# One fill per token tile behind its second scatter, and the second layer of the sixth chunk computed in the dispatch

## The chip, the cores and the metric

The kernel runs on one core of a Trainium2 chip. Its time is the device time of that core in microseconds (us). A core has TensorE (PE, matmuls; PEld are its weight loads), VectorE (DVE), ScalarE (ACT), GpSimd (POOL) and SyncE (SP), which run their own instruction streams and meet at semaphores. DMAs are issued by SP (plain ones) and by POOL (indirect ones, where each row goes to an address from a list).

## What is computed

An alignment step adds a context to x, and then a mixture of experts runs over the 4 x 1024 = 4096 tokens. What matters here is the second part, with 16 experts of which each token takes two, and a shared network of two layers for all tokens:

```python
    x = x + _L0_xattn_ref(ctx_1024, _layernorm(x, axis=-1))
    x = x + _L0_ffn_ref(_layernorm(x, axis=-1), ...)

        weights, idx = _gate(xf, gate_w, gate_b)            # two of 16 experts for each token
        combine = (jax.nn.one_hot(idx, E, dtype=xf.dtype) * weights[..., None]).sum(1)
        h1 = jnp.einsum('td,edi->tei', xf, We1) + be1
        h3 = jnp.einsum('td,edi->tei', xf, We3) + be3
        h = jax.nn.silu(h1) * h3
        yo = jnp.einsum('tei,eid->ted', h, We2) + be2
        y = jnp.einsum('te,ted->td', combine, yo)
        z = jax.nn.silu(xf @ ws1 + bs1) * (xf @ ws3 + bs3) @ ws2 + bs2
        return (y + z).reshape(shape)
```

DIM is 256, the inner size of an expert 128, that of the shared network 256.

## The kernel before

The tokens are 32 tiles of 128. Up to about 185 us of the trace the alignment is computed, which the change does not touch. After it the work has three stages.

**Dispatch.** In four groups of eight tiles (GT = 8) the gate picks two experts and two slots for each token, and for every tile ACT writes the normalised rows to stage. POOL then writes each tile twice to the table slot_rows in device memory, once for each of its two experts (w = 0, 1): an indirect DMA on line 594, "a scatter" below. It waits for routed, which DVE signals once a group when the slots are written (line 1445), and for staged, which ACT signals once a tile. Behind each scatter stand two fills of aa_row (line 600), a tile that nobody reads any more. Each fill waits for the one before it through the semaphore paced, so they take time on POOL and do nothing else:

```python
                    for k in range(2):
                        if T or w or k:
                            pool.wait_ge(paced, 4 * T + 2 * w + k)
                        pool.memset(aa_row[:, :], 0.0).then_inc(paced, 1)
```

Meanwhile PE, ACT and DVE compute the shared network. It is cut into eight chunks of 512 tokens, numbered 0 to 7. shared_h(g, m) is one half (m = 0, 1) of the first layer of chunk g (line 1011), ACT takes the silu of it (line 743), DVE multiplies (shared_act_half, line 1347), shared_z(g) is the second layer (lines 1031 and 1033), and shared_add(g) adds its result to xk (line 1361). With EARLY = 5 and AHEAD = 1, the chunks 0 to 5 have their first layer in the dispatch, and 0 to 4 also their second. The second layer of the sixth chunk, shared_z(5), waits in the tail.

**Expert pipeline.** SP fills gaps of slot_rows (line 466), loads the biases (line 469), waits until all fills and all 64 scatters have landed, and then loads the 79 slot tiles one by one into xs (line 474). A slot tile is transposed on PE (line 1103), goes through the first layer of its expert (line 1113) and the second (line 1123), and POOL scatters the result rows to the tensor results (line 607). DVE copies half of the expert's weights into w_now (line 1538) and ACT the other half. Each engine has its steps in an order of its own, the same for all slot tiles; the function pipeline runs them, 17 steps written out, then a loop of eight a turn, then the rest.

**Tail.** The result rows are loaded into back (line 501) when all result scatters have landed for the tokens concerned. ACT scales rows by the gate's weights (line 816), DVE adds them (combine, lines 1564 and 1568), and between them the shared network of the chunks 6 and 7 is computed. ys_far, the source of half of the result scatters, lies in the same memory as silu, so the first silu of the tail waits until they have landed. SP stores out (lines 511 and 514).

Of the kernel before, what the change touches and what calls it, by code (L numbers as in the profile page):

```python
# [40 lines left out]
GT = 8  # L41
LAG = 2
EARLY = 5
AHEAD = 1
CONSTS = 10


def build(nc, x, ctx, gate_w, gate_b, we1, be1, we2, be2, we3, be3, ws1, bs1, ws2, bs2, ws3, bs3, out):
# [343 lines left out]
    with nc.Block() as block:  # L392
# [127 lines left out]
        def _(pool):  # L520
# [69 lines left out]
            for T in range(TILES):  # L590
                pool.wait_ge(routed, T // GT + 1)
                pool.wait_ge(staged, T + 1)
                for w in range(2):
                    pool.indirect_dma_start(  # L594
                        out=slot_rows, out_offset=bass.IndirectOffsetOnAxis(ap=slot[:, w, T:T + 1], axis=0),
                        in_=stage[:, T, :], in_offset=None).then_inc(scattered[T % GT // (GT - LAG)], 16)
                    for k in range(2):
                        if T or w or k:
                            pool.wait_ge(paced, 4 * T + 2 * w + k)
                        pool.memset(aa_row[:, :], 0.0).then_inc(paced, 1)  # L600

# [17 lines left out]
        def _(act):  # L619
# [138 lines left out]
            for g in range(TILES // GT):  # L758
# [21 lines left out]
                squares(*range(n + 3, n + GT))  # L780
            for g in range(TILES // GT - 1, EARLY + AHEAD):
                for m in range(MS):
                    shared_silu_half(g, m)
# [51 lines left out]
        def _(pe):  # L835
# [251 lines left out]
            warm_up(4, psD[0])  # L1087
            for g in range(TILES // GT - 1, EARLY + AHEAD):
                shared_h(g, 0)
                shared_h(g, 1)  # L1090
                shared_z(g - 1)

            pe_expert = [pe.alloc_register(f"pe_expert{u}") for u in range(8)]
# [33 lines left out]
            pe.wait_ge(expert_weights_loaded, 112)  # L1127
            pe.wait_ge(act_ready, 2 * (EARLY + AHEAD))
            pipeline(pe, pe_step_of)
            shared_z(5)  # L1130
            shared_h(6, 0)
# [8 lines left out]
        def _(dve):  # L1140
# [374 lines left out]
            dve.tensor_scalar(landed[:, :], te[:, 0:8], -ROUND, 16.0, ALU.add, ALU.mult).then_inc(landed_ready, 1)  # L1515
            for g in range(TILES // GT, EARLY + AHEAD):
                shared_act_half(g, 0)
                shared_act_half(g, 1)
                shared_add(g - 1)

            dve_expert = [dve.alloc_register(f"dve_expert{u}") for u in range(8)]
# [60 lines left out]

            shared_add(5)
            dve.wait_ge(z_used, 12)
            combine(0, 0)
# [43 lines left out]
```

## Time and profile before

| | us |
|---|---|
| median of three runs | 506.53 (504.05 to 506.87) |
| the profiled execution | 504.6 |
| span of its trace | 502.6 |

The profile is of one execution; its span is 2.0 us less than its device time. Busy in it are PE 340.9 us (68% of the span), DVE 358.3, ACT 215.4 and POOL 177.0. These shares are means over stages that differ: what a change is worth in one is read from the stage. In a list of waits a row names the engine and tile that sat idle, and what ended the wait; "issue" is time without a releaser that the profile shows. In a timeline, rows stand in order of their start.

### The profile page before, as it was taken

The numbers are of one execution on the slowest core, as the hardware profiler recorded it, in microseconds if no ns is written. First come the engines' busy times: TensorE is split into PE (matmuls) and PEld (weight loads), VectorE is DVE, ScalarE is ACT, GpSimd is POOL, SyncE is SP. The second block draws the span as 40 slices with busy tenths as digits, with TensorE's granted clock in tenths as the row PEclk, the third lists the DMA queues.
The fourth block names the chain that finished last, engine by engine and source line by source line (L and its number), as shares of the span: only waits on it lengthen the run. The fifth ranks groups of instructions, "written<-read, shape, count | busy, mean of one in ns | idle before, by whom it ended". The sixth has DMA issues, their size and how long they took to land.

```text
span 502.6 us, 10965 instructions
## 1 busy us (share of the span) xinstructions
PE 340.9 (68%) x2360; PEld 260.6 (52%) x2361; DVE 358.3 (71%) x2007; ACT 215.4 (43%) x588; POOL 177.0 (35%) x310
## 2 busy tenths in 40 slices
PE   5851000009991687989999910899988988897974
PEld 4741000009991364455545600877878877776543
DVE  4958999999999559867986310466666666665687
ACT  3654100002218366785741100555555555553591
POOL 8000100000000000777777776154545545555200
PEclk9995555555555698879999975899999999999997
DMA  8404896980001100222226721544444443444974
GB/s 332 177 5 119 265 308 154 216 268 1 25 1 52 48 2 1 80 79 75 75 94 218 246 83 64 138 142 147 133 142 133 140 127 113 140 121 178 414 279 167
DMA packets 48362, 69.11 MB, mean 138 GB/s; under 512 B 10486, under 2 KB 38588, under 8 KB 46655
## 3 DMA queue, kind: packets, MB, share of 16 engines
q1 hardware_dynamic: 41423, 51.76, 34.2%
q0 software_dynamic: 6864, 16.86, 9.3%
q8 instruction: 15, 0.25, 0.2%
q14 instruction: 28, 0.23, 0.2%
q10 hardware_dynamic: 32, 0.02, 0.0%
HBM read 39.33 MB, written 31.24 MB: 140 GB/s over the span
## 4 chain that ended last, share of the span: by engine, by line
PE 45%; ACT 11%; SPq 10%; DVE 9%; issue 8%; POOL 8%; DMA 6%; ACTq 1%; POOLq 0%; another core or an unknown queue 0%; DVEq 0%
PE psT L1113 16%; POOL slot_rows L594 6%; PE psD L924 5%; PE psT L1123 5%; PE psT L1011 3%; PE psD L1103 3%; PE psT L917 3%; ACT psC L698 3%; SPq L421 2%; DMA xk<-in_x 2%; SPq L426 2%; POOL aa_row L600 2%; ACT back L816 2%; PE psT L864 2%; SPq L444 2%
## 5 line engine op out<-in xcount | busy, mean ns | idle before, releaser
L1113 PE MATMUL psT<-xsT,w_now 128*128 128x128 f32 x632 | 87.7, 282 | 14.9 <-ACT xsT L798 12.2
L1113 PEld LDWEIGHTS psT<-xsT,w_now 128*128 128x128 f32 x632 | 77.6, 193 | 22.1 <-ACT xsT L798 16.3
L594 POOL DMA_INDIRECT slot_rows<-stage,slot x64 | 63.0, 985 | 42.6 <-issue 22.2
L1011 PE MATMUL psT<-x2T,sw 128*128 128x512 f32 x128 | 58.2, 595 | 0.5 <-DVE silu L1347 0.5
L917 PE MATMUL psT<-ident,xk 128*128 128x128 f32 x64 | 15.3, 424 | 61.1 <-DMA xk<-in_x 61.1
L607 POOL DMA_INDIRECT results<-ys_near,idx x40 | 39.5, 988 | 43.8 <-PE psT L1113 24.0
L607 POOL DMA_INDIRECT results<-ys_far,idx x39 | 38.4, 984 | 35.2 <-PE psT L1113 20.9
L1123 PE MATMUL psT<-w,hgT 128*128 x158 | 47.3, 382 | 1.5 <-DVE ys_far L1531 1.5
L1103 PE MATMUL psD<-ident,xs 128*128 128x128 f32 x158 | 31.0, 278 | 25.2 <-DMA xs<-slot_rows 25.2
L798 ACT ACTIVATE xsT<-psD 128x256 f32<-128x256 f32 x79 | 29.3, 371 | 43.0 <-PE psD L1103 40.0
L917 PEld LDWEIGHTS psT<-ident,xk 128*128 128x128 f32 x64 | 13.8, 242 | 61.2 <-issue 61.2
L690 ACT ACTIVATE xT<-psT 128x512 f32<-128x512 f32 x16 | 8.7, 594 | 85.2 <-PE psT L917 85.2
L805 ACT ACTIVATE sg<-psT,w 128x128 f32<-128x128 f32 x79 | 28.9, 366 | 37.4 <-PE psT L1113 30.8
L1550 DVE SCALAR_TENSOR_TENSOR hgT<-psT,w,sg 128x128 f32<-128x128 f32 x79 | 27.7, 350 | 23.5 <-ACT sg L805 19.8
L584 POOL IOTA tile_no<- 128x79 f32 x1 | 0.2, 216 | 124.1 <-PE psT L956 124.1
L1538 DVE COPY w_now<-w 128x256 f32 x79 | 27.2, 344 | 20.1 <-issue 15.2
L1103 PEld LDWEIGHTS psD<-ident,xs 128*128 128x128 f32 x158 | 22.1, 144 | 34.0 <-issue 26.1
L794 ACT ACTIVATE w_now<-w 128x256 f32 x79 | 32.9, 417 | 14.0 <-issue 10.0
L1011 PEld LDWEIGHTS psT<-x2T,sw 128*128 128x128 f32 x128 | 23.1, 190 | 24.8 <-issue 22.0
L1544 DVE SCALAR_TENSOR_TENSOR idx<-xs,rowf 128x1 int32<-128x1 f32 x79 | 16.8, 213 | 24.4 <-DMA xs<-slot_rows 22.9
L924 PEld LDWEIGHTS psD<-gwT,xT 128*128 128x128 f32 x128 | 28.2, 333 | 0.0
L924 PE MATMUL psD<-gwT,xT 128*128 128x16 f32 x128 | 27.5, 366 | 0.0
(244 smaller groups left out, 803.2 us busy)
## 6 DMA issues: line engine op xcount, KB each, us to landing
xs<-slot_rows SPq DMA_DIRECT2D x79, 129.0 KB
back<-results SPq DMA_DIRECT2D x8, 1024.0 KB, 12.1
slot_rows<-fill SPq DMA_DIRECT2D x32, 129.0 KB, 6.6
xc<-in_x SPq DMA_DIRECT2D x4, 1024.0 KB, 8.8
xk<-in_x SPq DMA_DIRECT2D x4, 1024.0 KB, 12.3
out<-xk SPq DMA_DIRECT2D x7, 512.0 KB, 3.3
w<-in_L_ffn_We SPq DMA_DIRECT2D x1, 2048.0 KB, 12.9
b<-in_L_ffn_be SPq DMA_DIRECT2D x1, 2048.0 KB
```

The costliest lines, as they stand in the source:

```text
L594: pool.indirect_dma_start(out=slot_rows, out_offset=bass.IndirectOffsetOnAxis(ap=slot[:, w, T:T + 1], axis=0), in_=stage[:, T, :], in_offs ...
L607: pool.indirect_dma_start(out=results, out_offset=bass.IndirectOffsetOnAxis(ap=idx[:, u:u + 1], axis=0), in_=ys(u), in_offset=None, bounds ...
L794: act.activation(w_now[:, (c + 2) % 4, 1, :], w13f[:, bass.ds(E * WD + e, 2 * I)], ACT.Copy).then_inc(w_act, 1)
L798: act.activation(xsT[:, (c + 1) % 2, :, :].rearrange("p c t -> p (c t)"), psX[(c + 1) % 2], ACT.Copy).then_inc(xT_copied, 1)
L805: act.activation(sg[:, c % 2, :], psH[c % 2][:, 0:P], ACT.Silu, bias=w13f[:, bass.ds(e + D, 1)]).then_inc(silu_done, 1)
L917: mm = pe.transpose(psT[n % 2][c][:, k, :], xk[:, 4 * n + k, c * P:(c + 1) * P], ident[:, :])
L924: mm = pe.matmul(psL[:, 4 * n + k, :], xT[:, n % 2, c, k, :], gwT[:, c, :], start=(c == 0), stop=(c == KC - 1))
L1011: mm = pe.matmul(psT[m][w][:, :, :].rearrange("p a b -> p (a b)"), (sw1, sw3)[w][:, c, m * P:(m + 1) * P], x2T[:, g, c, :], start=(c == 0) ...
L1103: mm = pe.transpose(psX[r % 2][:, k * P:(k + 1) * P], xs[:, r % 8, k * P:(k + 1) * P], ident[:, :])
L1113: mm = pe.matmul(psH[c % 2][:, lo:lo + P], w_now[:, c % 4, k, lo:lo + I], xsT[:, c % 2, k, :], start=(k == 0), stop=(k == KC - 1))
L1123: pe.matmul(psY[c % 2], hgT[:, (c - 2) % 4, :], w2f[:, bass.ds(e, D)], start=True, stop=True).then_inc(y_done, 1)
L1550: dve.scalar_tensor_tensor(out=hgT[:, c % 4, :], in0=psH[c % 2][:, P:2 * P], scalar=w13f[:, bass.ds(e + D + 1, 1)], in1=sg[:, c % 2, :], o ...
```

## The change

Of the four fills of a tile one is left, behind the second scatter; it waits for the fill of the tile before. AHEAD is gone and EARLY is 6: PE, ACT and DVE run the chunks 3 to 5 as before, and now the second layer of chunk 5 and its additions follow them ahead of the expert pipeline. They are gone from the tail, together with DVE's wait for them.

```diff
-EARLY = 5
-AHEAD = 1
+EARLY = 6
...
-                    for k in range(2):
-                        if T or w or k:
-                            pool.wait_ge(paced, 4 * T + 2 * w + k)
-                        pool.memset(aa_row[:, :], 0.0).then_inc(paced, 1)
+                if T:
+                    pool.wait_ge(paced, T)
+                pool.memset(aa_row[:, :], 0.0).then_inc(paced, 1)
...
-            for g in range(TILES // GT - 1, EARLY + AHEAD):
+            for g in range(TILES // GT - 1, EARLY):
                 shared_h(g, 0)
                 shared_h(g, 1)
                 shared_z(g - 1)
+            shared_z(EARLY - 1)
...
-            pe.wait_ge(act_ready, 2 * (EARLY + AHEAD))
+            pe.wait_ge(act_ready, 2 * EARLY)
             pipeline(pe, pe_step_of)
-            shared_z(5)
             shared_h(6, 0)
...
-            for g in range(TILES // GT, EARLY + AHEAD):
+            for g in range(TILES // GT, EARLY):
                 shared_act_half(g, 0)
                 shared_act_half(g, 1)
                 shared_add(g - 1)
+            shared_add(EARLY - 1)
...
-            shared_add(5)
-            dve.wait_ge(z_used, 12)
             combine(0, 0)
```

On POOL, the dispatch of the first tiles, before (slot_rows<-stage is a scatter, aa_row a fill, the names in brackets are the semaphores waited for):

```order
L594 DMA slot_rows<-stage,slot 69632x258 [waits staged,routed]
L600 MEMSET aa_row 128x77 [waits paced] x2
L594 DMA slot_rows<-stage,slot 69632x258
L600 MEMSET aa_row 128x77 [waits paced] x2
L594 DMA slot_rows<-stage,slot 69632x258 [waits staged,routed]
```

and in the changed kernel:

```order
L593 DMA slot_rows<-stage,slot 69632x258 [waits staged,routed]
L593 DMA slot_rows<-stage,slot 69632x258
L598 MEMSET aa_row 128x77 [waits paced]
L593 DMA slot_rows<-stage,slot 69632x258 [waits staged,routed]
L593 DMA slot_rows<-stage,slot 69632x258
```

The two scatters of a tile now stand next to each other, and one fill stands between two tiles.

On DVE, what lies between the last multiplications of the shared network and the first index of the expert pipeline (silu is shared_act_half, xk<-psC is shared_add, w_now the weight copy), before:

```order
L1347 SCALAR_TENSOR_TENSOR silu<-psT,sb_66,silu 128x512 [waits silu_ready] x2
L1361 TENSOR_TENSOR xk<-psC,xk 128x2x256 [waits z_ready] x2
L257 TENSOR_LOAD etab [waits expert_weights_loaded,biases_loaded]
L260 ISA
L1538 COPY w_now<-w_60 128x256
```

and in the changed kernel:

```order
L1345 SCALAR_TENSOR_TENSOR silu<-psT,sb_66,silu 128x512 [waits silu_ready] x2
L1359 TENSOR_TENSOR xk<-psC,xk 128x2x256 [waits z_ready] x4
L256 TENSOR_LOAD etab [waits expert_weights_loaded,biases_loaded]
L259 ISA
L1537 COPY w_now<-w_60 128x256
```

Two additions have come in ahead of the weight copies, those of chunk 5.

On PE, the end of the dispatch in the changed kernel (psC<-bs_rows and psC<-sw are the second layer; psD<-ident,xs is the first transpose of the expert pipeline):

```order
L1029 MATMUL psC<-bs_rows,onesb 128x256 [waits z_used,act_ready]
L1031 MATMUL psC<-sw_64,silu 128x256 x2
L1029 MATMUL psC<-bs_rows,onesb 128x256
L1031 MATMUL psC<-sw_64,silu 128x256 x2
L1029 MATMUL psC<-bs_rows,onesb 128x256 [waits z_used]
L1031 MATMUL psC<-sw_64,silu 128x256 x2
L1029 MATMUL psC<-bs_rows,onesb 128x256
L1031 MATMUL psC<-sw_64,silu 128x256 x2
L1102 MATMUL psD<-ident,xs 128x128 [waits act_ready,xs_loaded0,expert_weights_loaded,etab_ready]
```

Before, such a piece of twelve matmuls stood once, for chunk 4, between the first layer of chunk 5 and this transpose; now it stands twice in a row, for chunk 4 and chunk 5.

## Rows read from the trace of the kernel before

**Rows 1.** Busy time by stage: stretch, length, engines, PE's clock, DMA share, GB/s.

```profile
290.00:315.50 25.50, 0.27 (x3) 0.03 (x1) 1.81 (x5) 0.00 (x0) 16.34 (x39) 0.60 0.22 75
```

**Rows 2.** The waits: who, for whom, us in total, times, longest.

```profile
PE psD L1103 <- DMA xs<-slot_rows: 25.2, 1, 25.2
POOL slot_rows L594 <- issue: 22.2, 62, 0.6
```

**Rows 3.** The chain that ended last: start, length, what.

```profile
310.10 2.57 DMA slot_rows<-stage,slot
313.21 2.16 DMA xs<-slot_rows
```

**Rows 4.** POOL's timeline in the dispatch; last a count of all fills (ns min/median/max).

```profile
199.78 1.17 POOL L594 DMA_INDIRECT slot_rows<-stage,slot  x1 [19.82 <-DVE slot L1445]
...
203.45 0.97 POOL L594 DMA_INDIRECT slot_rows<-stage,slot  x1 [0.57 <-issue]
...
204.98 0.97 POOL L594 DMA_INDIRECT slot_rows<-stage,slot  x1 [0.16 <-issue]
...
206.92 0.97 POOL L594 DMA_INDIRECT slot_rows<-stage,slot  x1 [0.57 <-issue]
...
310.10 0.97 POOL L594 DMA_INDIRECT slot_rows<-stage,slot  x1 [0.16 <-issue]
...
L600 POOL MEMSET aa_row<- x128: 164/178/277, 201.0 to 311.3; 128x77 f32 x128
```

**Rows 5.** DVE's timeline: the slots of the second and third group.

```profile
217.80 0.17 DVE L1445 CAST slot<-slotf 128x16 int32<-128x16 f32 x1
...
240.13 0.17 DVE L1445 CAST slot<-slotf 128x16 int32<-128x16 f32 x1
```

**Rows 6.** Result scatters: one near the end, and a count (ns min/median/max).

```profile
466.11 0.99 POOL L607 DMA_INDIRECT results<-ys_far,idx  x1 [0.30 <-issue]
...
L607 POOL DMA_INDIRECT results<-ys_near,idx x40: 984/984/1106, 323.6 to 463.1; - x40
```

**Rows 7.** Timeline of the one long scatter of the dispatch.

```profile
261.96 1.48 DVE L1502 TENSOR_TENSOR passed_e<-tend,tile_no 128x1264 f32<-128x1264 f32 x1
...
262.41 1.87 POOL L594 DMA_INDIRECT slot_rows<-stage,slot  x1 [0.57 <-issue]
```

**Rows 8.** PE's timeline in the tail: first and last row of chunk 5's second layer.

```profile
464.42 0.27 PE L1031 MATMUL psC<-bs_rows,onesb 96*128 96x256 bf16 x1
...
467.46 1.03 PE L1033 MATMUL psC<-sw,silu 128*128 128x256 f32 x4
```

**Rows 9.** Timeline at the end of the dispatch, PE's last row and DVE behind it.

```profile
289.24 1.03 PE L1033 MATMUL psC<-sw,silu 128*128 128x256 f32 x4
...
290.30 0.69 DVE L1361 TENSOR_TENSOR xk<-psC,xk 128x512 f32<-128x512 f32 x1 [1.26 <-issue]
291.27 0.29 DVE L1538 COPY w_now<-w 128x256 f32 x1 [0.28 <-issue]
```

**Rows 10.** PE's timeline at the start of the expert pipeline.

```profile
315.50 1.37 PE L1103 MATMUL psD<-ident,xs 128*128 128x128 f32 x4 [25.23 <-DMA xs<-slot_rows]
316.66 2.05 PE L1113 MATMUL psT<-xsT,w_now 128*128 128x128 f32 x8
...
321.67 1.06 PE L1113 MATMUL psT<-xsT,w_now 128*128 128x128 f32 x8
```

**Rows 11.** The tail: one step of the chain, PE's and ACT's timeline.

```profile
467.40 6.28 DMA results<-ys_far,idx
...
468.33 14.50 PE L1011 MATMUL psT<-x2T,sw 128*128 128x512 f32 x32
...
473.83 0.69 ACT L743 ACTIVATE silu<-psT,sb 128x512 f32<-128x512 f32 x1 [4.08 <-DMA results<-ys_far,idx]
```

**Rows 12.** Busy time in short stretches, columns as in Rows 1.

```profile
290.00:296.00 6.00, 0.27 (x2) 0.00 (x0) 1.70 (x4) 0.00 (x0) 4.47 (x12) 0.91 0.19 66
...
316.00:318.00 2.00, 1.99 (x9) 1.66 (x9) 0.00 (x0) 1.07 (x3) 0.00 (x0) 0.50 0.65 174
```

More of the change, by code:

```diff
@@ L1087, in _ @@
             warm_up(4, psD[0])
-            for g in range(TILES // GT - 1, EARLY + AHEAD):
+            for g in range(TILES // GT - 1, EARLY):
                 shared_h(g, 0)
```

## Prediction, written before the changed kernel ran

> **What bounds the kernel now.** I read the table by stage first, then the waits, then the chain, then the timeline of POOL. Cut by stages, the table has between the dispatch and the expert pipeline a hole of 25.5 us in which PE is busy for 0.27 us [rows 1]. The hole is what this change can reach. The list of waits [rows 2] says what ends it: PE sat idle 25.2 us until the first load of xs from slot_rows. The chain [rows 3] says what the load waited for: the last of 64 scatters starts at 310.10 us, its data lands 2.57 us later, SP issues the load at 313.21 us and PE starts 2.2 us after that. So from the scatter's start to PE's first transpose at 315.50 us lie 5.40 us, which no line of the diff touches, and before it stands one row of work on POOL that runs from 199.78 us, the first scatter, to 310.10 us.
>
> Is that row held up by anything but itself? It waits 19.82 us for DVE's slots ahead of the first scatter [rows 4]; of the other 63, 62 have only "issue" in front of them [rows 2], which is no wait on another engine. The slots of the second and the third group of eight tiles are written at 217.8 and 240.1 us [rows 5]. With a period of 3.47 us a tile (203.45 to 206.92 us [rows 4]) POOL reaches them at 227.5 and 255.3 us. POOL is bound by its own instructions.
>
> **The fills.** One tile is now [rows 4]: scatter 0.97, two fills 0.40, a gap of 0.16, scatter 0.97, two fills 0.40, a gap of 0.57 (the fills are what is left of 1.53 us between the starts of 203.45 and 204.98, and of 1.94 us up to 206.92). That is 3.47 us. The two gaps follow the same thing, a pair of fills; the longer one has in it the wait on staged, an instruction of its own, and the wait on routed. The change leaves scatter, scatter, one fill, the two waits.
> - Second scatter behind the first. Both fills go, 0.40 us. What the gap between two scatters without a fill is, no row shows directly. From below: nothing, and the pair starts 0.97 us apart, 0.56 less than today's 1.53. From above: the result scatters of the tail start 1.29 us apart (466.11 us [rows 6] and 467.40 us [rows 11]) with a gap of 0.30 in which the sequencer has a register operation, a semaphore and a register move to do; that saves 0.24. I take the gap of 0.16, that of a scatter with no wait in front of it, so 1.13 us and 0.40 saved. It is nearer because the three small instructions of the 0.30 are not there between w = 0 and w = 1.
> - First scatter behind the fill. One of two fills goes. Two take 0.40 and one takes 0.18 [rows 4], so 0.22 saved. The remaining fill waits for the fill of the tile before, which is long done, and so no longer for its neighbour. If the sequencer therefore gets to the two waits earlier, up to 0.41 of the gap of 0.57 goes too; from the other side the gap stays as it is. I take 0.22.
> - Sum: 32 pairs by 0.40 is 12.8, 31 steps between tiles by 0.22 is 6.8, together 19.6 us. A tile is then 2.85 us. POOL meets the second group at 222.6 and the third at 245.4 us, 4.6 and 5.1 us behind the slots [rows 5], so it still starves nowhere. The last scatter starts at 290.5 us and PE can begin on the experts at 295.9 us.
>
> One scatter of the 64 takes 1.87 us instead of 0.97; it starts at 262.41 us, inside a two-input instruction of DVE of 1.48 us [rows 7]. Denser scatters can meet such an instruction twice, 0 to 0.9 us more than the once that is in the time of before; I leave it at 0. The Trainium skill, GPSIMD Engine Reference, section Specifications, says that GpSimd shares its SBUF interfaces with VectorE and contends with DVE instructions that have two SBUF inputs. The row at 262.41 us agrees. By that rule the sum would be 18.7 instead of 19.6, and it is a rule that speaks against packing the scatters.
>
> **The second layer of the sixth chunk.** In the tail it is four pieces of one row on line 1031 and one on line 1033 that run from 464.42 to 468.49 us, 4.1 us, and two additions on DVE, each as long as the 0.69 us of the chunk before [rows 8, 9]. It moves behind the second layer of the fifth chunk (number 4), whose last matmul ends at 290.27 us [rows 9]. Its input is there before its banks are, since DVE multiplies the silu halves ahead of the additions in its order; the banks come free with the additions of chunk 4, of which the second starts at 290.30 us and ends at 291.0 us. So PE is done at 290.27 + 4.07, which is 294.3 us. DVE adds the last half from 294.4 to 295.1 us, and as the first weight copy follows the last addition by 0.97 us [rows 9], the weights of the first expert tile lie ready at 295.7 us, where the first layer of that tile can start 1.16 us behind the transposes (315.50 to 316.66 us [rows 10]), at 297.1 us. The cover is thus the remaining wait for the scatters, and it is thin: 1.6 us on PE, 1.4 us on DVE. If the scatters came out faster still, the start of the first layer would be held at 295.7 us. That caps the gain of this stage at 316.66 - 295.7, 21.0 us.
>
> In the tail the 4.1 us go from PE and 1.4 us from DVE, and I put their worth at nothing. The next silu on ACT starts at 473.83 us because it waits 4.08 us for the DMA of the last result scatter [rows 11]: its source tile shares memory with silu. That scatter starts at 467.40 us and lands 6.28 us later [rows 11]. The first layer of the last two chunks is four halves in 14.5 us, 3.6 us each [rows 11]; the first half would now be ready at 468.0 us instead of 471.9 us, both before 473.83 us. DVE can add the first results some 3 us earlier and then waits longer for the same silu. From there DVE and ACT run to the end as before. What can be lost is bounded too: with its first two halves done 4 us earlier, PE pauses for about as long before the third, and if the clock falls to half there, as it has at the start of the pipeline [rows 10], a half takes up to 3.6 us longer, of which ACT's work between two silus (eight scalings, some 3.3 us in all) covers most. I take 0 and keep +1 us for the range.
>
> **The clock at the start of the pipeline.** Behind the hole the granted clock is 0.50 up to 318 us [rows 12], and the first eight matmuls of an expert tile take 2.05 us against 1.06 us later [rows 10]. In the stretch 290 to 296 us the clock is 0.91 although PE stopped at 290.27 us: it falls to half in the last microsecond or so of it. A pause of 1.6 us (294.3 to 295.9 us) is far shorter, so I expect full clock at the first tile. That is worth 0.99 us on those eight; the four transposes take 0.6 us less, partly behind ACT. Bounds are 0 and 1.6, I take 1.0.
>
> **Sum.** 504.6 us for the profiled execution (span 502.6), minus 19.6, minus 1.0, gives 484.0 us. That execution lies 1.9 us under the median of the three runs, 506.53, and inside their 504.05 to 506.87; I move the number up by a fourth of that, to 484.5 us.
>
> **Rivals.**
> 1. Scatters need more than their record. The 0.97 us may not be all that POOL spends, and the fills may have been hiding the rest. Then two scatters start 1.29 us apart as in the tail [rows 6, 11]: 32 by 0.24 is 7.7, with 6.8 it is 14.5 us. The first transpose comes at 301.0 us, PE has paused 6.7 us and starts at half clock, so the 1.0 is not gained. 504.6 - 14.5 is 490.1 us. For it: no result scatter starts sooner than 1.29 us behind another. Against: the gap grows with what the sequencer has to do, 0.16 without anything and 0.30 with three small instructions. The Trainium skill, Perfetto Trace Analysis, section DMA Instruction — SWDGE (GPSIMD), says that such an instruction has no start marker and that its end is that of the descriptor writing. By that rule this rival is the case.
> 2. The sequencer runs ahead. Both gaps shrink, the gain on POOL passes 21 us, and the end of the moved second layer decides: 21.0 + 1.0 leaves 482.6 us. For it: the fill no longer waits for its neighbour.
> 3. Slower. The fills keep a second scatter from stalling. If the second scatter of each tile takes 1.87 us, as the one at 262.41 us, in place of 0.97, this is 32 by 0.90, 28.8 us, against the 19.6 gained: a tile takes 3.75 us, the pipeline starts 9 us later and the time is 513.8 us. It decides from 22 of 64 scatters on. For it: the one row there is. Against: the 79 result scatters, none longer than 1.11 us [rows 6], and the DVE instruction beside the one row.
> 4. The change does not do what it says, because something other than the scatters ends the hole, such as the fills of slot_rows by SP or the biases. But the load is issued 0.5 us after the last scatter has landed (310.10 + 2.57 against 313.21 us [rows 3]), as behind a wait for it: 1 in 100.
>
> **How the numbers follow.** The forecast with one of the bounds next to it 0.50, rival 1 0.22, rival 2 0.12, rival 3 0.08. The rest, 0.08, is for a case between rivals 1 and 3 in which a quarter or so of the pairs stall (some 7 us, 491.7 us) or the thin cover is gone. A measurement of this kernel can tell about 0.5%, 2.5 us. Forecast, rivals 1 and 2 and most of the rest lie beyond it: faster 0.88. Slower 0.08 is rival 3, and same is 0.04. The range takes rivals 1 and 2 in with their bounds: 480.5 is rival 2 with 2 us for the spread of runs, 492.0 is rival 1 with 1.9 us.
>
> **What the profile of the changed kernel would show.** The starts of a pair of scatters 1.13 us apart (1.29 is rival 1, about 1.0 rival 2, a row of 1.87 at many second scatters rival 3), and 2.85 us from tile to tile. The last scatter at 290.5 us, PE's first transpose near 296 us, its pause before it under 3 us with the clock at 1.00. The moved second layer directly behind the one before it, up to 294.3 us, and nothing of it in the tail. The silu in the tail still waits for the DMA of the results. I am wrong if POOL's row is not shorter, or if PE's or DVE's wait at the start is for each other and not for xs, or if the tail changes length by more than 1 us.

## The result, and the profile after

The changed kernel is slower. Its median is 518.73 us (515.86 to 521.25), that of the kernel before on the same chip 505.67 us (503.96 to 506.98). The ratio is 1.025, 95% interval 1.022 to 1.028. The forecast was 484.5 us and its range ended at 492.0. The profiled execution has a span of 515.4 us against 502.6, 12.8 us more.

The rows of after that answer to [rows 1] and [rows 12], in the same columns (stretch, length, busy PE, PEld, DVE, ACT, POOL, PE's clock, DMA share, GB/s), and ahead of them the stretch of the dispatch:

```profile
199.00:290.00 91.00, 61.45 (x238) 33.41 (x239) 46.15 (x165) 41.21 (x98) 50.91 (x72) 0.77 0.20 70
290.00:316.00 26.00, 25.53 (x94) 14.21 (x93) 15.13 (x32) 3.84 (x6) 17.70 (x24) 1.00 0.51 158
...
316.00:330.00 14.00, 13.26 (x56) 8.38 (x54) 5.91 (x9) 3.15 (x6) 0.00 (x0) 1.00 0.72 235
...
290.00:296.00 6.00, 5.53 (x25) 2.53 (x24) 4.49 (x16) 1.99 (x4) 2.19 (x4) 1.00 0.06 22
```

The hole between dispatch and experts is gone: PE is busy for 25.53 of 26 us where it had 0.27. But most of what it does there it had finished by 290.27 us before, since from 199 to 290 us it did only 61.45 us of work (85.55 us before).

The waits of after, as in [rows 2]:

```profile
POOL slot_rows L593 <- DVE slot L1443: 50.9, 4, 19.8
ACT x2T L725 <- remote: 28.4, 5, 9.8
...
POOL slot_rows L593 <- issue: 14.3, 60, 0.3
...
ACT silu L741 <- remote: 9.2, 1, 9.2
...
DVE xk L1341 <- remote: 8.2, 2, 7.9
```

The wait of 25.2 us for xs is not in the list any more. POOL waits 50.9 us for DVE's slots, of which 19.8 stand ahead of the first scatter as before; 31.1 us are new. "remote" is a wait whose releaser the trace doesn't show; this kernel has one core, and before, neither ACT's copies to x2T nor DVE's take of xk had such a wait. POOL's timeline, as in [rows 4]:

```profile
202.08 0.96 POOL L593 DMA_INDIRECT slot_rows<-stage,slot  x1 [0.30 <-issue]
203.04 0.18 POOL L598 MEMSET aa_row<- 128x77 f32 x1
203.38 0.97 POOL L593 DMA_INDIRECT slot_rows<-stage,slot  x1 [0.16 <-issue]
204.65 1.03 POOL L593 DMA_INDIRECT slot_rows<-stage,slot  x1 [0.30 <-issue]
...
229.95 0.96 POOL L593 DMA_INDIRECT slot_rows<-stage,slot  x1 [8.61 <-DVE slot L1443]
...
261.63 0.96 POOL L593 DMA_INDIRECT slot_rows<-stage,slot  x1 [11.25 <-DVE slot L1443]
...
293.34 0.96 POOL L593 DMA_INDIRECT slot_rows<-stage,slot  x1 [11.23 <-DVE slot L1443]
...
297.19 1.62 POOL L593 DMA_INDIRECT slot_rows<-stage,slot  x1 [0.31 <-issue]
...
313.49 0.96 POOL L593 DMA_INDIRECT slot_rows<-stage,slot  x1 [0.30 <-issue]
```

POOL's own row did get shorter: a tile takes 2.57 us (202.08 to 204.65) instead of 3.47. The 64 scatters now run in four bursts of 21 us with breaks of 8.6, 11.3 and 11.2 us between them, in which the next slots are not there, and the last one starts at 313.49 us, 3.4 us later than before.

Why the slots come late is seen on PE, ACT and DVE in the first burst. The timelines of after:

```profile
207.61 0.60 PE L980 MATMUL psD<-ident,stage 128*128 128x128 f32 x4
211.90 0.70 PE L980 MATMUL psD<-ident,stage 128*128 128x128 f32 x4 [1.98 <-issue]
212.40 3.58 PE L1009 MATMUL psT<-x2T,sw 128*128 128x512 f32 x4
215.81 0.52 PE L971 MATMUL psC<-ctx_parts,maskT 77*128 77x273 bf16 x3
221.18 1.11 PE L980 MATMUL psD<-ident,stage 128*128 128x128 f32 x4 [4.86 <-ACT stage L730]
225.50 0.86 PE L980 MATMUL psD<-ident,stage 128*128 128x128 f32 x4
...
210.76 0.60 ACT L725 ACTIVATE x2T<-psD 128x512 f32<-128x512 f32 x1 [3.45 <-remote]
211.25 0.59 ACT L730 ACTIVATE stage<-xk,sm 128x256 f32<-128x256 f32 x1
...
220.05 0.60 ACT L725 ACTIVATE x2T<-psD 128x512 f32<-128x512 f32 x1 [7.22 <-issue]
...
226.40 0.60 ACT L725 ACTIVATE x2T<-psD 128x512 f32<-128x512 f32 x1 [1.56 <-PE psD L980]
...
223.70 0.44 DVE L1341 TENSOR_TENSOR xk<-psC,xk 128x273 f32<-128x273 f32 x1 [7.93 <-remote]
```

ACT's copy of psD to x2T needs PE's four transposes and nothing else. The transposes end at 208.2, 212.6 and 226.4 us; the copies start at 210.76, 220.05 and 226.40 us. In the burst the copy is 2.6 and 7.5 us late, 5 us behind the end of the burst it is not late at all. (The wait at 220.05 us is one of these too, although the view calls it "issue".) Nor was it before, with the scatters at the old rhythm (ends 207.84 and 229.03 us):

```profile
207.24 0.60 PE L982 MATMUL psD<-ident,stage 128*128 128x128 f32 x4
...
228.43 0.60 PE L982 MATMUL psD<-ident,stage 128*128 128x128 f32 x4
...
207.88 0.60 ACT L727 ACTIVATE x2T<-psD 128x512 f32<-128x512 f32 x1 [1.44 <-issue]
...
229.07 0.60 ACT L727 ACTIVATE x2T<-psD 128x512 f32<-128x512 f32 x1 [3.13 <-PE psD L982]
```

DVE's addition at 223.70 us needs the matmuls on L971 that end at 216.3 us: 7.4 us late.

Whose signals are late? All these late waits are for PE. PE itself had gone on: at 215.81 us it starts matmuls that stand behind the transposes which the copy at 220.05 us waits for. In the other direction nothing is late: ACT's stage ends at 211.84 us (L730 above), and PE starts on it at 211.90 us, in the middle of the burst. The semaphore updates that the trace recorded say the same. Each was held against the end of the last instruction before it that makes this update, over the stretch of the scatters. Of 41 updates by PE 12 come more than 1 us behind, up to 9.5 us; of 44 by ACT none is later than 0.01 us; of 86 by DVE seven come 0.3 to 1.1 us behind. In the kernel before no update of any engine is as much as 0.5 us late.

So while scatters start every 1.3 us, what PE signals reaches ACT and DVE microseconds late. ACT and DVE stand still for it, and PE in turn for them, the next slots come late, POOL runs dry, the signals recover, the next burst begins. The chain of waits of after, as in [rows 3], ends on this side:

```profile
306.59 9.83 another core or an unknown queue
...
328.62 0.88 PE psC L1031 x4
...
330.30 0.30 DVE w_now L1537
...
330.74 1.13 PE psT L1112 x8
```

PE's shared work, with the moved second layer at its end, is done at 329.5 us. The first layer of the first expert tile starts at 330.74 us, 14.1 us later than at 316.66 us [rows 10]. The rest of the kernel takes 184.7 us instead of 185.9.

### The profile page after: what moved, and what is told of

Read it like the earlier page. It is cut to its first block, busy times and chain, and to the rows that moved or that the text cites. A ratio compares the mean times of both kernels' runs of the same rounds, so it can differ in the third digit from the quotient of the medians.

```text
span 515.4 us, 10868 instructions
## 1 busy us (share of the span) xinstructions
PE 348.7 (68%) x2360; PEld 259.8 (50%) x2361; DVE 357.7 (69%) x2007; ACT 214.6 (42%) x588; POOL 160.2 (31%) x214
## 4 chain that ended last, share of the span: by engine, by line
PE 34%; DVE 33%; ACT 11%; issue 9%; another core or an unknown queue 8%; DMA 1%; DVEq 1%; ACTq 1%; POOL 0%; POOLq 0%; SPq 0%
PE psT L1112 15%; PE psT L1122 4%; PE psT L1009 4%; DVE V L1310 3%; DVE R L1278 3%; DVE A L1316 3%; DVE M L1284 3%; PE psD L1102 2%; DVE F L1276 2%; DVE mask L1306 2%; DVE M L1274 2%; DVE A L1317 2%; ACT back L814 2%; ACT stage L730 2%
## 5 line engine op out<-in xcount | busy, mean ns | idle before, releaser
L1112 PE MATMUL psT<-xsT,w_now 128*128 128x128 f32 x632 | 86.9, 280 | 14.1 <-ACT xsT L796 8.0
L593 POOL DMA_INDIRECT slot_rows<-stage,slot x64 | 62.9, 983 | 65.2 <-DVE slot L1443 50.9
L1009 PE MATMUL psT<-x2T,sw 128*128 128x512 f32 x128 | 67.3, 672 | 4.8 <-DVE silu L1345 4.8
L1009 PEld LDWEIGHTS psT<-x2T,sw 128*128 128x128 f32 x128 | 26.3, 217 | 33.0 <-issue 25.9
L1549 DVE SCALAR_TENSOR_TENSOR hgT<-psT,w,sg 128x128 f32<-128x128 f32 x79 | 27.7, 350 | 19.3 <-ACT sg L803 11.9
L1345 DVE SCALAR_TENSOR_TENSOR silu<-psT,sb,silu 128x512 f32<-128x512 f32 x16 | 12.0, 748 | 32.2 <-ACT silu L741 31.1
L980 PE MATMUL psD<-ident,stage 128*128 128x128 f32 x64 | 12.7, 333 | 27.6 <-ACT stage L730 21.3
L725 ACT ACTIVATE x2T<-psD 128x512 f32<-128x512 f32 x16 | 9.5, 596 | 48.9 <-remote 28.4
L980 PEld LDWEIGHTS psD<-ident,stage 128*128 128x128 f32 x64 | 9.1, 170 | 36.2 <-ACT stage L730 25.1
## 6 DMA issues: line engine op xcount, KB each, us to landing
xk<-in_x SPq DMA_DIRECT2D x4, 1024.0 KB, 12.8
w<-in_L_ffn_We SPq DMA_DIRECT2D x1, 2048.0 KB, 12.7
```

The source lines that it names most:

```text
L593: pool.indirect_dma_start(out=slot_rows, out_offset=bass.IndirectOffsetOnAxis(ap=slot[:, w, T:T + 1], axis=0), in_=stage[:, T, :], in_offs ...
L1009: mm = pe.matmul(psT[m][w][:, :, :].rearrange("p a b -> p (a b)"), (sw1, sw3)[w][:, c, m * P:(m + 1) * P], x2T[:, g, c, :], start=(c == 0) ...
L1112: mm = pe.matmul(psH[c % 2][:, lo:lo + P], w_now[:, c % 4, k, lo:lo + I], xsT[:, c % 2, k, :], start=(k == 0), stop=(k == KC - 1))
L1549: dve.scalar_tensor_tensor(out=hgT[:, c % 4, :], in0=psH[c % 2][:, P:2 * P], scalar=w13f[:, bass.ds(e + D + 1, 1)], in1=sg[:, c % 2, :], o ...
```

## The experiments

Each ratio is to the kernel before on the same chip, with its 95% interval. "Late waits" are those of PE, ACT and DVE in the dispatch with a releaser named remote; as the wait at 220.05 us shows, the views call a few late ones "issue", so the sums are low. Each kernel has one profiled execution, and waits are read from that one.

**The two parts apart.** The first kernel has the order of the changed one and the four fills a tile of the one before.

```diff
-                if T:
-                    pool.wait_ge(paced, T)
-                pool.memset(aa_row[:, :], 0.0).then_inc(paced, 1)
+                    for k in range(2):
+                        if T or w or k:
+                            pool.wait_ge(paced, 4 * T + 2 * w + k)
+                        pool.memset(aa_row[:, :], 0.0).then_inc(paced, 1)
```

> The changed kernel with the four fills of a tile put back: only the second layer of the sixth chunk is moved. Theory (the denser scatters make signals between the engines late, the move is harmless): no idle of ACT, DVE or PE behind an unknown releaser in the dispatch, the last scatter at 310 us, PE at the experts at 315.5 us, time 504 to 507, as before. Rival (the move itself costs, since it makes the dispatch longer): 510 or more.

503.12 us, ratio 1.003 (1.000 to 1.005). No late waits on ACT or DVE. PE ends its dispatch with the moved layer and waits 24.8 us for xs:

```profile
315.94 1.49 PE L1103 MATMUL psD<-ident,xs 128*128 128x128 f32 x4 [24.77 <-DMA xs<-slot_rows]
```

The move alone is worth nothing, as predicted. The second kernel is the one before with only the fills changed (the diff above the other way round, on the old order).

> The kernel before with one fill per tile behind the second scatter, and the second layer of the sixth chunk still in the tail. Theory (denser scatters): four stalls of 7 to 10 us as in the changed kernel; PE's shared work ends 4.1 us sooner than there, so the time is 513 to 518. Rival (the move costs): 484 to 490.

506.52 us, 1.011 (1.005 to 1.017). The fills alone bring the late waits (ACT's x2T 27.7 us in 5, DVE's xk 14.6 in 2) and three breaks of POOL. The experts' first layer starts at 323.74 us with no wait for xs ahead of it. With the move on top it starts 7.0 us later, of which the moved layer itself is 4.1: where PE's work and not the scatters ends the dispatch, the move is on the path.

**Is it the pair without a fill between?** One fill behind each scatter, which waits for the fill before it:

```diff
-                if T:
-                    pool.wait_ge(paced, T)
-                pool.memset(aa_row[:, :], 0.0).then_inc(paced, 1)
+                    if T or w:
+                        pool.wait_ge(paced, 2 * T + w)
+                    pool.memset(aa_row[:, :], 0.0).then_inc(paced, 1)
```

> The changed kernel with one fill behind every scatter, each waiting for the fill before. The scatters then start 1.31 us apart (0.97 + 0.18 + 0.16) in place of 1.29 on the mean, but no two are next to each other. If the rate of the scatters makes the signals late: the same stalls, 514 to 519. If it is two scatters without a fill between them: no stall, the last scatter at about 285 us, PE bound by its own work at 294 us, 482 to 487.

512.56 us, 1.021 (1.013 to 1.028), late waits on x2T 34.9 us in 6. No two scatters are adjacent and nothing is better. The opposite is a pair without a fill between, but all four fills behind it, each waiting for the one before:

```diff
-                if T:
-                    pool.wait_ge(paced, T)
-                pool.memset(aa_row[:, :], 0.0).then_inc(paced, 1)
+                for k in range(4):
+                    if T or k:
+                        pool.wait_ge(paced, 4 * T + k)
+                    pool.memset(aa_row[:, :], 0.0).then_inc(paced, 1)
```

> The changed kernel with four fills a tile as before, but all four behind the second scatter: each tile still has two scatters 1.27 us apart, and the tiles start some 3.6 us apart. If the mean rate makes the signals late: no stalls, the last scatter at about 314 us, 507 to 510. If it is two scatters next to each other: the stalls stay, over 515.

508.42 us, 1.013 (1.007 to 1.018), and no late wait at all. A pair here starts 1.28 us apart and a tile takes 3.65 us:

```profile
204.15 0.97 POOL L593 DMA_INDIRECT slot_rows<-stage,slot  x1 [0.57 <-issue]
205.43 0.96 POOL L593 DMA_INDIRECT slot_rows<-stage,slot  x1 [0.30 <-issue]
206.38 0.85 POOL L599 MEMSET aa_row<- 128x77 f32 x4
207.80 0.97 POOL L593 DMA_INDIRECT slot_rows<-stage,slot  x1 [0.57 <-issue]
```

A close pair does no harm, so it is the rhythm over several scatters. What is lost here is POOL's: its last scatter starts at 316.6 us and PE waits 31.4 us for xs.

**Number of fills, wait or rhythm?** Three kernels on the base of the one before have more fills, cut smaller, and none that holds POOL: six of 12 columns behind the second scatter, two of 38 and three of 25 columns behind each. The two:

```diff
+                    for k in range(2):
+                        at = 2 * (2 * T + w) + k
+                        if at >= 2:
+                            pool.wait_ge(paced, at - 1)
+                        pool.memset(aa_row[:, 38 * k:38 * k + 38], 0.0).then_inc(paced, 1)
```

> The kernel before (second layer of the sixth chunk in the tail), with six small fills of aa_row behind the second scatter, each on its own 12 columns, so that none waits for a fill of its own tile. A tile then takes about 0.97 + 0.30 + 0.97 + 6 x 0.15 + 0.16, some 3.3 us, near the 3.47 of before, but POOL is never held at a wait. If the mean rate of the scatters makes the signals late: no stalls, 498 to 504. If it is that POOL no longer stops at a wait for its own fill: the stalls stay, in each group, and the time is over 505.

510.05 us, 1.012 (1.008 to 1.015). Six fills of 12 columns took 0.33 us together, so the scatters still start 1.37 us apart on the mean. x2T late by 36.6 us in 7.

> The kernel before with two fills of 38 columns behind each scatter, neither waiting for the other: scatters about 1.47 us apart, no wait. Rate theory: between the 1.29 us that stalls and the 1.73 us that does not; if the threshold is below, no stalls, the last scatter at about 295 us and 488 to 492, if above, stalls that begin later in the group. Theory of the wait: stalls as with 1.29 us.

510.46 us, 1.011 (1.007 to 1.015), 1.35 us apart on the mean, x2T 34.9 us in 6.

> The kernel before with three fills of 25 columns behind each scatter, none waiting for another: scatters about 1.62 us apart, no wait. Rate theory with a threshold below this: no stalls, the last scatter near 303 us, 496 to 500. Theory of the wait: the stalls stay.

511.49 us, 1.015 (1.012 to 1.018), 1.39 us apart, x2T 36.7 us in 6. The fourth has a single fill of 77 columns behind each scatter, for which the next scatter waits:

```diff
-                    for k in range(2):
-                        if T or w or k:
-                            pool.wait_ge(paced, 4 * T + 2 * w + k)
-                        pool.memset(aa_row[:, :], 0.0).then_inc(paced, 1)
+                    pool.memset(aa_row[:, :], 0.0).then_inc(paced, 1)
+                    pool.wait_ge(paced, 2 * T + w + 1)
```

> The kernel before with one fill behind each scatter, and the next scatter waits for this fill: scatters about 1.5 us apart by the gap of a short wait, at most 1.72. Rate theory: as the run with two free fills each, if the spacing is the same. Theory of the wait: no stalls at all, the last scatter at 295 to 310 us, 488 to 504.

491.10 us, 0.972 (0.968 to 0.976), the first gain. Start to start it is 1.42 us; x2T is late by 9.4 us in 3. POOL stands three times for 1.8 to 3.0 us more than its rhythm. The view says "issue", but each time it is the first scatter of a group of eight tiles, and it starts 0.8 us behind the end of DVE's cast of that group's slots: breaks for slots again, only short (8.0 us of idle time in sum). The third:

```profile
274.62 0.17 DVE L1443 CAST slot<-slotf 128x16 int32<-128x16 f32 x1
...
275.56 1.05 POOL L594 DMA_INDIRECT slot_rows<-stage,slot  x1 [2.70 <-issue]
```

Wait and rhythm were changed together here, so the next three part them: one long fill each without a wait for it, of about 200 and of 128 columns (in tiles that are dead by then), and 112 columns with the wait. They differ from the diff above in tile, columns and wait alone. The one of 128 columns (that of 200 takes all 192 of stats, and at w = 1 mean_w and aa_row one behind the other):

```diff
+                    if T:
+                        pool.wait_ge(paced, 2 * T + w - 1)
+                    pool.memset(mean_w[:, :] if w else stats[:, :, :].rearrange("p c s -> p (c s)")[:, 0:P], 0.0).then_inc(paced, 1)
```

> The kernel before with one long fill behind each scatter (192 or 205 columns of tiles that are dead by then, some 0.40 us), none waiting for a fill of its own tile: scatters about 1.55 us apart, and POOL never held at a wait for its own work. Spacing theory (signals come late when scatters start closer than some 1.4 us): no stalls, the last scatter near 298 us, 490 to 495. Theory of the wait (only a wait of POOL for its own fill keeps the others' signals on time): stalls of 30 us and more in sum, over 508.

486.49 us, 0.969 (0.965 to 0.972). A fill without a wait took less than I had reckoned, and the scatters start 1.45 us apart, not 1.55. One break for slots is left (8.2 us). No wait for the own fill is needed: the theory that the wait decides falls.

> As the run before with fills of 128 columns, 0.28 us: scatters 1.42 us apart as in the run with one fill and a wait for it, but without that wait. Spacing theory: as that run, a few short stalls (some 10 us in sum) and 489 to 495. Theory of the wait: long stalls, over 508.

500.18 us, 0.996 (0.993 to 0.998), with starts 1.35 us apart (expected 1.42): three breaks, x2T 27.5 us in 6.

```diff
-                    pool.memset(aa_row[:, :], 0.0).then_inc(paced, 1)
+                    pool.memset(stats[:, :, :].rearrange("p c s -> p (c s)")[:, 0:112], 0.0).then_inc(paced, 1)
                     pool.wait_ge(paced, 2 * T + w + 1)
```

> The kernel before with one fill of 112 columns behind each scatter and the next scatter waiting for it: scatters about 1.50 us apart. Both theories: no stalls at all or fewer than with 1.42 us; the last scatter near 295 us, PE's own work done at 291 us, PE at the experts at 300 us or a little later, 486 to 491, the fastest so far.

484.08 us, 0.964 (0.961 to 0.967), the fastest, with starts 1.45 us apart (expected 1.50). POOL has no break. The last scatter starts at 292.1 us, and PE comes to the experts 1.1 us before their data:

```profile
POOL slot_rows L594 <- DVE slot L1443: 19.8, 1, 19.8
...
ACT x2T L725 <- remote: 10.2, 4, 3.3
ACT silu L741 <- remote: 7.4, 1, 7.4
...
300.81 0.41 PE L1101 MATMUL psD<-ident,xs 128*128 128x128 f32 x2 [1.13 <-DMA xs<-slot_rows]
```

With the moved layer added to the kernel of 77 columns:

> The run with one fill and a wait for it (scatters 1.42 us apart), with the second layer of the sixth chunk moved into the dispatch as well. There PE's shared work and not the scatters ended the dispatch, so the moved 4.1 us have no cover: 3 to 4 us slower than without the move, some 495. If the move is free as I predicted, 491.

492.80 us, 0.984 (0.981 to 0.986) where it had 0.972 without. The move costs 1.2% there, some 6 us. The two profiled executions don't show it (spans 488.6 us with the move, 493.0 without): the one with the move is the fastest of its four, the one without the slowest of its four. POOL has one break here, of 6.7 us.

**Over how many scatters, and what of a scatter?** Two kernels have the dense rhythm of the changed one and make up for it by a pause now and then, to a mean of about 1.5 us: two longer fills behind every fourth scatter (as here), or eight behind every sixteenth (9 if T % 8 == 3).

```diff
+                for k in range(3 if T % 2 == 1 else 1):
+                    if filled:
+                        pool.wait_ge(paced, filled)
+                    pool.memset(stats[:, :, :].rearrange("p c s -> p (c s)") if k else aa_row[:, :], 0.0).then_inc(paced, 1)
+                    filled += 1
```

> The kernel before with one fill per token tile (spacing of the scatters about 1.30 us, as in the changed kernel) and, behind every fourth scatter, two longer fills (192 columns) that hold POOL for about 0.6 us more: a mean spacing of about 1.46 us, that of the two fastest kernels so far. If what delays the other engines depends on how many scatters start over a stretch of many, this runs like those: 484 to 492 us, at most one break of POOL for slots. If any three or four scatters at 1.30 us are enough, the late signals come as in the kernel with one fill (506 us).

492.03 us, 0.976 (0.973 to 0.979): no late wait on ACT or DVE with a pause behind every fourth scatter (mean 1.53 us). Three steps in four are 1.27 to 1.30 us here.

> The same with eight longer fills in a row behind every sixteenth scatter, some 2.4 us: again about 1.46 us on the mean, but sixteen scatters in a row at 1.30 us. The first late signals of the kernels at 1.30 us came 7 to 9 us into the first burst. If the stretch that counts is that short (six or so scatters), the signals come late here in each run of sixteen, and the time is 500 us or more. If only the mean over more than sixteen counts, it is 484 to 492 us as in the kernel with a pause behind every fourth.

495.07 us, 0.979 (0.973 to 0.986). With sixteen in a row the late waits are back (a silu 10.3 us, x2T 5.8 in 2, xk 8.6 in 2) and one break of POOL for 6.6 us; the late waits are 24.7 us in all, half of e2's 49.9. So four scatters at the dense rhythm do no harm when a pause follows. That the mean over tens does not decide is not shown: the pauses came out longer than planned in e13, and e14's mean of 1.49 us lies between e11's 1.46, with 24.9 us of late waits, and e13's 1.53, with none. The first late copy to x2T tells roughly when it begins: with the first scatter at 199 to 201 us, it starts between 210.8 and 215.4 us in the seven kernels of up to 1.39 us, in no order of their distance, and at 217.6 (e7), 233.2 (e11) and 240.0 us (e9) at 1.45 us. That looks like something that builds up over several scatters and dies away in a pause; no run shows what it is.

In the next kernel each scatter is followed by a second indirect DMA whose bound drops all rows but slot 0.

```diff
+                    pool.indirect_dma_start(
+                        out=sink, out_offset=bass.IndirectOffsetOnAxis(ap=slot[:, w, T:T + 1], axis=0),
+                        in_=stage[:, T, :], in_offset=None,
+                        bounds_check=0, oob_is_err=False).then_inc(dropped, 16)
```

> The kernel before with, in place of the two fills behind each scatter, a second indirect DMA of the same shape whose bound drops all rows but slot 0, into a tensor that nothing reads: POOL writes descriptors at the dense rhythm (about 1.28 us from one to the next), while rows move only at every second one, 2.56 us apart. POOL's row takes 128 by 1.28, 164 us, so the time is near 560 us whatever is the cause. If the issuing of indirect DMAs is what makes the other engines' signals late, ACT waits as in the changed kernel (some 28 us in waits of 2 to 10 us on stage copies) and PE's own work ends at 310 us or later. If it is the moving of rows, there are none of these waits and PE's own work ends near 291 us.

591.53 us, in a single run. The rhythm is that of the changed kernel, the bytes are about half (56 against 108 GB/s in the 10 us from 202 us on; the packets are the same, 386 and 386, more of them small), and the signals are later than in any other run: of 45 updates by PE 25 come more than 1 us behind, up to 18.8 us. The time is 31.5 us more than expected, of which 29.2 are POOL's new waits for slots. The rows:

```profile
ACT x2T L729 <- remote: 101.2, 10, 20.6
POOL slot_rows L596 <- DVE slot L1447: 49.0, 4, 19.8
ACT silu L745 <- remote: 35.7, 3, 14.3
DVE xk L1345 <- remote: 34.6, 3, 16.2
...
201.92 0.99 POOL L599 DMA_INDIRECT sink<-stage,slot  x1 [0.30 <-issue]
203.22 0.96 POOL L596 DMA_INDIRECT slot_rows<-stage,slot  x1 [0.31 <-issue]
...
240.21 0.60 ACT L729 ACTIVATE x2T<-psD 128x512 f32<-128x512 f32 x1 [19.52 <-remote]
```

It is thus not the bytes moved that hold the signals up, but something that goes with each indirect DMA that POOL issues: the writing of its descriptors, its packets, whose number stayed the same, or its semaphore increments. No run parts these three. The last kernel is that of 112 columns with 192.

> As the kernel with a fill of 112 columns behind each scatter that the next scatter waits for, but with 192 columns: spacing about 1.54 us. If spacing is what counts, the late signals are gone altogether, POOL's last scatter starts at 200 + 63 by 1.54, 297 us, and PE starts on the experts at about 302.5 us: 488 to 491 us, about 1% more than with 112 columns. If the late waits of the kernel with 112 columns (10 us of ACT's, 7.4 of one silu) were costing it more than that, it would be faster than 484 us.

491.79 us, 0.976 (0.972 to 0.980). Starts 1.52 us apart in most steps, not one late wait, last scatter at 297.2 us, and PE waits for xs again:

```profile
302.79 1.44 PE L1101 MATMUL psD<-ident,xs 128*128 128x128 f32 x4 [16.55 <-DMA xs<-slot_rows]
```

Side by side, by the mean distance of the starts within a burst:

| kernel | us apart | POOL's new waits for slots, us | ACT x2T late, us | all late waits, us | ratio |
|---|---|---|---|---|---|
| changed | 1.31 | 31.1 | 28.4 | 45.8 | 1.025 |
| e2, fill only | 1.31 | 29.8 | 27.7 | 49.9 | 1.011 |
| e3, one fill each, with the move | 1.33 | 29.9 | 34.9 | 51.9 | 1.021 |
| e6, two of 38 | 1.35 | 30.0 | 34.9 | 47.6 | 1.011 |
| e10, 128 free | 1.37 | 18.7 | 27.5 | 32.7 | 0.996 |
| e5, six of 12 | 1.37 | 24.0 | 36.6 | 50.0 | 1.012 |
| e8, three of 25 | 1.39 | 25.5 | 36.7 | 52.5 | 1.015 |
| e12, 77 with wait, with the move | 1.44 | 6.7 | 11.0 | 20.8 | 0.984 |
| e7, 77 with wait | 1.45 | 8.0 | 9.4 | 16.4 | 0.972 |
| e9, 200 free | 1.45 | 8.2 | 12.7 | 22.8 | 0.969 |
| e11, 112 with wait | 1.46 | 0 | 10.2 | 24.9 | 0.964 |
| e14, pause each 16th | 1.49 | 6.6 | 5.8 | 24.7 | 0.979 |
| e13, pause each 4th | 1.53 | 0 | 0 | 0 | 0.976 |
| e16, 192 with wait | 1.55 | 0 | 0 | 0 | 0.976 |
| before | 1.75 | 0.6 | 0 | 0 | 1 |
| e4, four behind, with the move | 1.85 | 0 | 0 | 0 | 1.013 |

Up to 1.39 us the signals are late by tens of microseconds in sum, at 1.44 to 1.49 us by about half of that, from 1.53 us on not at all, and the best time lies between, where what is left of the lateness costs less than what POOL gains. In all kernels PE's are the late signals; ACT's updates are never late, the latest of DVE's is 1.1 us behind (2.3 in e15) and the latest of POOL's own 1.3 us (e5).

## Why the prediction was wrong, point by point

- **What bounds the kernel.** Right: POOL's row ended the hole, and with a shorter row the hole shrinks. In e11 PE starts on the experts 14.7 us earlier than before and the time is 17.4 us less, in e16 it is 12.7 and 13.1 us.
- **Second scatter behind the first, 0.40 us saved.** The size was off. The gap is 0.30 us and not 0.16, start to start 1.27, so 0.26 is saved. That was rival 1's size for the pair, and the Trainium skill, Perfetto Trace Analysis, section DMA Instruction — SWDGE (GPSIMD), had it that the record doesn't show the start; the trace agrees as far as a fill of 0.18 us fits in between and lengthens the step by 0.03 us only.
- **First scatter behind the fill, 0.22 us saved.** Off in the other direction. The gap of 0.57 fell to 0.16: the sequencer does run ahead over both waits, the upper bound in that step. From 1.94 us the step went to 1.30.
- The two errors cancel only in part: a tile saves 0.90 us where 0.62 was forecast, and takes 2.57 us, not 2.85. Had nothing else changed, POOL would have been at its last scatter at 282 us (200.60 + 31 by 2.57 + 1.48), sooner than the 290.5 forecast.
- **"It still starves nowhere."** This is the step that failed. It compared POOL's new pace with the times at which DVE had written the slots before (217.8 and 240.1 us [rows 5]), as if those times did not depend on POOL. POOL was to meet the second and third group at 222.6 and 245.4 us; it could start on them at 229.95 and 261.63 us, and on the fourth at 293.34 us, with 31.1 us of new waits in sum against the 28 us that its shorter row gave (310.10 to 282). What denser scatters do to the other engines stood in the sum at 0 (at most 0.9 us, for a scatter that meets a DVE instruction); that they delay PE's signals to ACT and DVE was in no term and no rival. The fills were no waste: they kept the indirect DMAs far enough apart for these signals.
- **The moved layer is covered on PE.** It stands where it was forecast, behind the one before it, and with its cover it costs nothing (e1). The forecast 294.3 us for its end became 329.5, since the whole of PE's row was late, and the cover was gone. The cap that the moved layer puts on the start of the first expert layer (rival 2) was thought to lie 21 us before the old start; that layer started 14 us behind it.
- **The tail is worth nothing.** Right in e1. PE pauses there for 4.36 us ahead of its third half, where about 4 were forecast:

```profile
473.74 2.92 PE L1010 MATMUL psT<-x2T,sw 128*128 128x512 f32 x3 [4.36 <-DVE silu L1346]
```

- **The clock at the start.** The clock is 1.00 from 290 to 330 us and the first eight matmuls take 1.13 us instead of 2.05, the 1.0 us as forecast, but because PE never paused. In the dispatch the clock went from 0.94 to 0.77 with PE's pauses, which I had not in the sum.
- **Rival 3.** The right sign by the wrong mechanism. Two scatters of 64 are longer than 1.1 us in the bursts behind the first (1.62 and 1.18 us); it needed 22. Its rule, and mine on the port shared with DVE, had next to no part in this. **Rival 4** is out: in e16 PE starts on the experts 5.6 us behind the start of the last scatter, before it was 5.4.

What stays open is how an indirect DMA delays what PE signals to ACT and DVE, and why ACT's own updates stay on time. The Trainium skill, DMA: Bandwidth & Descriptors, section Why a DMA increments its semaphore by 16 and not by 1, says that all 16 DMA engines post an increment of their own for such a DMA, whatever its shape. That would fit e15, where as many DMAs with half the bytes do the harm; no run here takes the increments away, and the descriptors' writing and the packets go with each DMA just as well. Nor is it settled why the rest of the kernel, from the first expert layer to the end, takes between 179.5 (e2) and 186.0 us (e16; before 185.9) without following any of the edits; a part of e2's lead on the changed kernel is in that spread.

## What to carry to other kernels

A filler instruction between DMAs on a queue may be pacing that other engines live on; before it is removed, test one longer filler and one shorter, and look for waits whose producer ended long before. When one engine's row is made denser, the times at which its inputs come may not be taken from the old trace as if they were fixed. Work that is moved under a hole costs nothing only as long as the hole is there, so the two edits of a change have to be timed apart.

## What the runs showed of the hardware

- With indirect DMAs started by GpSimd every 1.27 to 1.39 us, semaphore updates by PE come late, the first of them 7 to 16 us behind the first DMA, by up to 11.6 us in e2 and 18.8 us in e15. At 1.45 us the late waits are a third to a half, at 1.53 us they are nil. ACT's updates are on time in every run. The DMA engines are not full then: in the changed kernel their busy share is 0.3 in the 10 us from 202 us on.
- DMAs with nearly all rows dropped, in place of every second one, do it too (e15).
- Two scatters back to back start 1.27 us apart (0.97 in the record and 0.30 of gap). A fill of 0.18 us between them, not waited for, makes it 1.30, with two semaphore waits between them as well. Waiting for that fill makes it 1.42.
- Short fills are cheap: six of 12 columns took 0.33 us together (e5), one of 77 columns 0.18, one of 112 columns 0.20 (e11), one of 192 columns 0.27 (e16).
